# First weight chunk in two halves, U transposed at the start, low parts of the next x ahead of the Gram–Schmidt step

## The chip, the cores and the metric

One core of one Trainium2 chip runs the kernel. The metric is the device time of one execution in microseconds (us). The kernel before takes 129.31 us, the median of three runs (128.94 to 129.53).

## What is computed

There are B = 2 sequences of S = 1024 tokens with H = 256 features. Each sequence has one of E = 8 experts, named by `itok`. Biases, which the kernel keeps, are left out here except where they matter.

```
# first layer, one expert per sequence
h = gelu(x @ Wi[e] + bi[e])              # 256 -> 1024
r = h @ Wo[e] + bo[e] + x                # 1024 -> 256
x = (r - mean) * rsqrt(var + 1e-12) * gamma[e] + beta[e]
# second layer, on the output of the first
U_o, V_o = gram_schmidt(U), gram_schmidt(V)      # 256 x 32 each, 32 columns one after another
basis = U_o @ V_o.T
strength = sigmoid(w2 @ relu(w1 @ mean_tokens(x) + b1) + b2) * sigmoid(score)
response = ((x @ basis) @ basis.T[:, :32]) @ resp_w.T + resp_b + safety_bias
out = x + strength * response
```

## The kernel before

The kernel is written engine by engine, each with an instruction list of its own in program order, and semaphores between them. A wait holds everything that stands behind it on the same engine. Nothing is scheduled by a planner: the code's order is the order.

**Work.** The 2048 tokens are four blocks of 512 (`blk` 0 to 3; blocks 0 and 1 belong to sequence 0). In a block, TensorE multiplies x (transposed, features on the partitions) by Wi in eight "up units" of 128 of the 1024 hidden features each (`up_unit`), ScalarE applies the gelu, and TensorE multiplies by Wo into the two banks `dn0` and `dn1` (`down_half`). Matrices are used as a sum of a high part in reduced precision and a low part with the rest, so that each product is three: high by high, high by low, low by high. The contraction over 256 features has two steps of 128, k = 0 and 1, so one up unit is six matmuls of 512 columns.

**Splitting into parts.** For x, ScalarE copies the transposed x out of the banks `tp0` and `tp1` into `xT_hi` (`tx_evac`, L414), and VectorE subtracts to get `xT_lo` (`tx_rest`, L595). For Wi and Wo, one engine casts (`wi_hi`, `wo_hi`) and VectorE subtracts (`wi_rest`, L599; `wo_rest`, L603). Low parts of the hidden features are `h_lo` (`h_low`, L646).

**Loading.** SyncE issues nearly all transfers, one after another, on one queue. Wi of expert 0 comes in four chunks of 256 hidden features, each 128 x 2 x 256 numbers (L281, semaphores `wi_in`), then Wo as a whole (L287, `wo_in`). Behind chunk 0 stand the second value load and two small transfers for `bi_sb`. Chunk 0 is cast by VectorE (L756), the chunks 1 to 3 by ScalarE (`w0_part`, L472). Up units 0 and 1 use chunk 0; they are `first_units` (L968), a list of twelve matmuls written by hand. VectorE splits Wo in four pieces between the `h_low` of block 0 (L777, L603).

**Gram–Schmidt.** U and V are orthogonalised together on 64 partitions, from their Gram matrix, in 31 steps. A step goes between VectorE and GpSimd: VectorE spreads a row (`gs_spread`, L617), GpSimd computes a factor in four small operations (`gs_factor`, L358 to L364), VectorE eliminates (`gs_eliminate`, L625). `gs_step(i)` is elimination i followed by spreading i + 1. The places of the steps in VectorE's list are fixed by `GS_UNITS` and `GS_DOWNS`. U itself is transposed (`UT`) in `basis_setup`, in the middle of block 0's second `down_half`, beside the transposes of `resp_w`.

**Norm.** The normalisation of block `blk - 1` runs during block `blk`: `ln_gamma` (L693), the reciprocal root on GpSimd (L368), `ln_beta` (L705), and then TensorE transposes the result (`hs_transposes`, L943) inside the second `down_half`.

Of the kernel before, what the change touches and what calls it, by code (L numbers as in the profile page):

```python
# [5 lines left out]
P = 128  # L6
# [34 lines left out]
def cond_seq_kernel(nc, x, itok, score, Wi, bi, Wo, bo, gamma, beta, U, V, safety_bias,  # L41
# [8 lines left out]
    with ExitStack() as ctx:  # L50
# [105 lines left out]
        x_in = [sem(f"x_in{i}") for i in range(NB)]  # L156
        wi_in = [sem(f"wi_in{i}") for i in range(WC + 1)]
# [24 lines left out]
        wi0_hi = sem("wi0_hi")  # L182
        wi0_lo = sem("wi0_lo")
# [77 lines left out]
        def _(sp):  # L261
# [17 lines left out]
            for c in range(WC):  # L279
                cut = slice(c * WCUT, (c + 1) * WCUT)  # L280
                sp.dma_start(wi_raw[:, :, cut], wi_of(0)[:, :, cut]).then_inc(wi_in[c], 16)  # L281
                if c == 0:
                    e += [sp.value_load(idx[0:1, b:b + 1], min_val=0, max_val=E - 1) for b in range(1, B)]
                    for b in range(B):
                        sp.dma_start(bi_sb[b * NI:(b + 1) * NI, :],
                                     bi_rows[bass.ds(e[b] * NI, NI), :]).then_inc(bi_in, 16)
# [119 lines left out]
        def _(act):  # L406
# [98 lines left out]
            tx_evac(0, 1)  # L505
            w0_part(1)
# [3 lines left out]
            for blk in range(NB):  # L510
# [4 lines left out]
                if blk == 0:  # L515
# [16 lines left out]
                    nc.scalar.activation(UT[:], misc[0:R, 0:H], ACT.Copy)  # L532
# [50 lines left out]
        def _(dve):  # L583
# [171 lines left out]
            dve.wait_ge(wi_in[0], 16)  # L755
            v.tensor_copy(wi_cut(wi_hi, 0, 0), wi_raw[:, :, 0:WCUT]).then_inc(wi0_hi0, 1)  # L756
# [4 lines left out]
            dve.wait_ge(wi0_hi0, 1)  # L761
            wi_rest(0, 0, wi0_lo)
# [4 lines left out]
            for blk in range(NB):  # L767
# [41 lines left out]
                elif blk < CB:  # L809
# [4 lines left out]
                    gs_step(gs_at[blk, "down", 0])  # L814
                    for k in range(KH):
                        tx_rest(blk + 1, k)
                    for t in range(TB):
# [97 lines left out]
        def _(pe):  # L915
# [40 lines left out]
            def first_units():  # L956

                hh, hl, lh = (wi_hi, xT_hi), (wi_hi, xT_lo), (wi_lo, xT_hi)
                parts = [(0, 0, hh), (0, 1, hh), (1, 0, hh), (1, 1, hh),
                         (0, 0, hl), (1, 0, hl), (0, 1, hl), (1, 1, hl),  # L960
                         (0, 0, lh), (0, 1, lh), (1, 0, lh), (1, 1, lh)]
                pe.wait_ge(wi0_hi0, 1)
                for n, (it, k, (w, xs)) in enumerate(parts):
                    if it == 0:
                        pe.wait_ge(tx_lo if xs is xT_lo else tx_hi, k + 1)
                    if w is wi_lo:
                        pe.wait_ge(wi0_lo, 1)
                    last = nc.tensor.matmul(unit_bank[it][:], w[:, 0, k, it * P:(it + 1) * P], xs[:, 0, k, :],  # L968
                                            start=(n in (0, 2)), stop=(n in (9, 11)))
                    if n in (9, 11):  # L970
# [133 lines left out]
            def basis_setup():  # L1104
# [4 lines left out]
                for k in range(KH):  # L1109
                    nc.tensor.transpose(misc[0:R, k * P:(k + 1) * P], UV[:, 0, k, :], ident[:])  # L1110
# [147 lines left out]
            x_transposes(0, 1)  # L1258

# [50 lines left out]
```

## Time and profile before

| quantity | value |
|---|---|
| three runs, median (lowest, highest) | 129.31 us (128.94, 129.53) |
| profiled execution, its own time | 128.89 us |
| its span in the trace | 127.2 us |
| mean granted TensorE clock, share of full | 0.975 |

The profiled execution is one more execution, with the profiler on. Its span runs from the first to the last instruction that the trace shows; 1.7 us of the execution's time lie outside it. The trace shows for every instruction its start, its duration, and for an idle stretch of an engine the instruction or transfer that ended it. "PEld" is TensorE loading weights, which goes on beside a matmul before it; a semaphore wait of a matmul is carried by its weight load. "SPq" is the issuing of a transfer by SyncE.

### The profile page before, as it was taken

Reading aid. Unit: us, or ns where it says so; the run is one execution under the profiler, and the core shown is the slowest. Engines: PE = TensorE matmul, PEld = TensorE weight load, DVE = VectorE, ACT = ScalarE, POOL = GpSimd, SP = SyncE. Lnnn points to the kernel's source line nnn. Section 1 sums busy time; section 2 is a strip of 40 time slices with the busy share of each in tenths; the row PEclk is TensorE's granted clock in tenths of the full one; section 3 lists DMA queues with packets and bytes.
Section 4 is the critical chain, followed back from the end, with each engine's and each line's share of the span. In section 5 each row is a group of like instructions: output and inputs, shape, how many; then the busy total and the mean of one; then the engine's idle time right before and its main releaser. Section 6 shows DMA issues by size and latency. Waiting matters only on the chain.

```text
span 127.2 us, 2198 instructions
## 1 busy us (share of the span) xinstructions
PE 120.1 (94%) x638; PEld 98.7 (78%) x638; DVE 85.7 (67%) x281; ACT 78.8 (62%) x178; POOL 69.6 (55%) x153
## 2 busy tenths in 40 slices
PE   4979999999999999999999999999999999999860
PEld 4958888788888888888888888888899759795740
DVE  2376789654446976565699649187856689798580
ACT  4147998096868996729699940577997115426230
POOL 6156657265776557879566669654553031266130
PEclk9999999999999999999999999999999999999955
DMA  2779957994000000000000000000000000006245
GB/s 51 219 204 339 196 160 133 394 348 165 5 0 0 5 0 0 0 0 0 0 0 8 0 0 0 0 0 0 5 0 0 0 0 0 5 30 233 72 138 198
DMA packets 9732, 9.24 MB, mean 73 GB/s; under 512 B 1693, under 2 KB 9463, under 8 KB 9719
## 3 DMA queue, kind: packets, MB, share of 16 engines
q1 hardware_dynamic: 9174, 8.80, 23.6%
q10 hardware_dynamic: 544, 0.30, 0.8%
q8 instruction: 5, 0.08, 0.3%
q14 instruction: 9, 0.07, 0.1%
HBM read 7.00 MB, written 2.10 MB: 72 GB/s over the span
## 4 chain that ended last, share of the span: by engine, by line
PE 88%; DMA 3%; POOL 2%; SPq 2%; issue 1%; DVE 1%; ACT 1%; POOLq 0%; DVEq 0%
PE dn L1064 26%; PE up L1007 19%; PE dn L1030 9%; PE tp L1007 9%; PE misc L1007 4%; PE up L1182 4%; DMA wi_raw<-in_L_cond_Wi 3%; PE up L968 3%; PE tp L943 2%; PE dn L1082 2%; PE tp L928 2%; POOL xr L374 1%; PE misc L1211 1%; PE tp L1242 1%; PE up L1242 1%
## 5 line engine op out<-in xcount | busy, mean ns | idle before, releaser
L358 POOL TENSOR_TENSOR gs_n<-gs_row,half_pos 64x1 f32<-64x1 f32 x32 | 22.3, 697 | 26.9 <-DVE gs_row L617 26.7
L625 DVE SCALAR_TENSOR_TENSOR gs<-gs_row,gs_k,gs 64x32 f32<-64x32 f32 x31 | 7.5, 242 | 22.8 <-POOL gs_k L364 22.6
L363 POOL TENSOR_TENSOR gs_p<-gs_ne,neg_two 64x1 f32<-64x1 f32 x31 | 17.6, 569 | 2.4
L436 ACT ACTIVATE h_hi<-up,biT 128x512 fp32r<-128x512 f32 x20 | 14.0, 700 | 5.7 <-PE up L1007 3.4
L1064 PE MATMUL dn<-h_hi,wo_hi 128*128 128x512 f32 x48 | 15.9, 393 | 0.0
L1064 PE MATMUL dn<-h_hi,wo_lo 128*128 128x512 f32 x48 | 15.8, 393 | 0.0
L1064 PE MATMUL dn<-h_lo,wo_hi 128*128 128x512 f32 x48 | 15.6, 392 | 0.0
L646 DVE TENSOR_TENSOR h_lo<-up,h_hi 128x512 fp32r<-128x512 f32 x20 | 13.6, 679 | 2.2 <-ACT up L438 2.2
L1007 PE MATMUL up<-xT_hi,wi_hi 128*128 128x512 f32 x36 | 14.5, 402 | 0.0
L1007 PE MATMUL up<-xT_lo,wi_hi 128*128 128x512 f32 x36 | 14.0, 390 | 0.0
L438 ACT ACTIVATE up<-up,biT 128x512 f32<-128x512 f32 x20 | 13.3, 667 | 0.0
L368 POOL TENSOR_TENSOR rstd<-ve,half_neg 128x1 f32<-128x1 f32 (+1 forms) x7 | 5.6, 798 | 12.4 <-DVE ve L676 5.4
L362 POOL TENSOR_TENSOR gs_ne<-gs_n,gs_guard 64x1 f32<-64x1 f32 x31 | 9.8, 316 | 2.4
L1007 PE MATMUL up<-xT_hi,wi_lo 128*128 128x512 f32 x36 | 11.1, 390 | 0.0
L428 ACT ACTIVATE hsT<-tp 128x512 f32<-128x512 f32 (+2 forms) x10 | 4.8, 487 | 10.0 <-PE tp L943 10.0
L1064 PEld LDWEIGHTS dn<-h_hi,wo_hi 128*128 128x128 f32 x48 | 9.0, 188 | 1.8
L1064 PEld LDWEIGHTS dn<-h_hi,wo_lo 128*128 128x128 f32 x48 | 9.0, 188 | 1.7
L1064 PEld LDWEIGHTS dn<-h_lo,wo_hi 128*128 128x128 f32 x48 | 8.9, 188 | 1.8
L1030 PE MATMUL dn<-wo_hi,h_lo 128*128 128x256 f32 x32 | 8.7, 303 | 0.0
L1030 PE MATMUL dn<-wo_hi,h_hi 128*128 128x256 f32 x32 | 8.6, 299 | 0.0
L1030 PE MATMUL dn<-wo_lo,h_hi 128*128 128x256 f32 x32 | 8.6, 294 | 0.0
L364 POOL TENSOR_TENSOR gs_k<-gs_p,gs 64x1 f32<-64x1 f32 x31 | 7.1, 228 | 2.4
(188 smaller groups left out, 284.0 us busy)
## 6 DMA issues: line engine op xcount, KB each, us to landing
xr<-in_x SPq DMA_DIRECT2D x4, 512.0 KB, 8.4
wo_raw<-in_L_cond_Wo SPq DMA_DIRECT2D x2, 1024.0 KB, 8.1
out<-xr SPq DMA_DIRECT2D x6, 256.0 KB, 2.3
wi_raw<-in_L_cond_Wi SPq DMA_DIRECT2D x4, 256.0 KB, 3.6
wi_raw<-in_L_cond_Wi SPq DMA_DIRECT2D x1, 1024.0 KB, 6.3
gb<-in_L_cond_gamma SPq DMA_DIRECT2D x2, 128.0 KB, 4.8
gb<-in_L_cond_beta SPq DMA_DIRECT2D x2, 128.0 KB, 6.2
out<-xr ACTq DMA_DIRECT2D x1, 256.0 KB, 2.6
```

What stands on the lines that cost most here:

```text
L358: finish(g.tensor_tensor(gs_n[:, i:i + 1], d, half_pos[0:2 * R, :], ALU.pow), norms_in if last else pool_seq)
L362: finish(g.tensor_tensor(gs_ne[:, i:i + 1], gs_n[:, i:i + 1], gs_guard[:, i:i + 1], ALU.add))
L363: finish(g.tensor_tensor(gs_p[:, i:i + 1], gs_ne[:, i:i + 1], neg_two[0:2 * R, :], ALU.pow))
L364: finish(g.tensor_tensor(gs_k[:, i:i + 1], gs_p[:, i:i + 1], gs[:, i:i + 1], ALU.mult), f_done)
L368: finish(g.tensor_tensor(rstd[:, d:d + n], ve[:, d:d + n], half_neg[:, 0:n], ALU.pow), rstd_done, n)
L436: nc.scalar.activation(h_hi[:, it, :], unit_bank[it][:], ACT.Gelu, bias=bias)\
L438: nc.scalar.activation(unit_bank[it][:], unit_bank[it][:], ACT.Gelu, bias=bias)\
L625: v.scalar_tensor_tensor(out=gs[:, cols], in0=gs_row[:, i % 2, cols], scalar=gs_k[:, i:i + 1], in1=gs[:, cols], op0=ALU.mult, op1=ALU.subt ...
L646: v.tensor_tensor(h_lo[:, u % NI, :], unit_bank[u % NI][:], h_hi[:, u % NI, :].bitcast(F32), ALU.subtract).then_inc(hlo_done, 1)
L1007: last = nc.tensor.matmul(unit_bank[it][:], w[:, b, k, cut], xs[:, s, k, :], start=(n == 0), stop=(n == len(order) - 1))
L1030: last = nc.tensor.matmul(dn[d % 2][:, 0:H], h[:, k, cut], w[:, b, k, :], start=False, stop=(n == len(order) - 1))
L1064: last = nc.tensor.matmul(dn[half][:], w[:, b, k, cut], h[:, k, :], start=(n == 0), stop=(n == len(order) - 1))
```

## The change

Four things are altered.

1. Chunk 0 of Wi is fetched by two transfers of 128 x 256 numbers, k = 0 and k = 1, with a semaphore each, and VectorE casts and subtracts it in two halves. `wi0_hi0` counts to 2, and the subtraction of k = 0 has a semaphore of its own, `wi0_lo0`.
2. `first_units` goes by k: the k = 0 matmuls of both units stand ahead of the k = 1 matmuls.
3. The two transposes of U leave `basis_setup` and stand at the start, behind those of x, into the free right half of `dn1`; ScalarE's copy `UT` stands behind the two `tx_evac(0, ...)`.
4. In blocks 1 and 2, `tx_rest(blk + 1, k)` for both k stands ahead of the Gram–Schmidt step that it stood behind.

```diff
             for c in range(WC):
                 cut = slice(c * WCUT, (c + 1) * WCUT)
-                sp.dma_start(wi_raw[:, :, cut], wi_of(0)[:, :, cut]).then_inc(wi_in[c], 16)
-                if c == 0:
+                if c > 0:
+                    sp.dma_start(wi_raw[:, :, cut], wi_of(0)[:, :, cut]).then_inc(wi_in[c], 16)
+                else:
+                    for k in range(KH):
+                        sp.dma_start(wi_raw[:, k, cut], wi_of(0)[:, k, cut]).then_inc(wi0_k_in[k], 16)
...
             tx_evac(0, 0)
             tx_evac(0, 1)
+            act.wait_ge(gram_pe, 2)
+            nc.scalar.activation(UT[:], dn[1][0:R, H:2 * H], ACT.Copy)
             w0_part(1)
...
                     act.wait_ge(setup_pe, 3)
-                    nc.scalar.activation(UT[:], misc[0:R, 0:H], ACT.Copy)
                     nc.scalar.activation(rwT[:], misc[0:R, H:2 * H], ACT.Copy).then_inc(setup_act, 1)
...
-            dve.wait_ge(wi_in[0], 16)
-            v.tensor_copy(wi_cut(wi_hi, 0, 0), wi_raw[:, :, 0:WCUT]).then_inc(wi0_hi0, 1)
+            for k in range(KH):
+                dve.wait_ge(wi0_k_in[k], 16)
+                v.tensor_copy(wi_hi[:, 0, k, 0:WCUT], wi_raw[:, k, 0:WCUT]).then_inc(wi0_hi0, 1)
             gs_spread(0)
 
             tx_rest(0, 0)
             tx_rest(0, 1)
-            dve.wait_ge(wi0_hi0, 1)
-            wi_rest(0, 0, wi0_lo)
+            dve.wait_ge(wi0_hi0, KH)
+            for k in range(KH):
+                v.tensor_tensor(wi_lo[:, 0, k, 0:WCUT], wi_raw[:, k, 0:WCUT],
+                                wi_hi[:, 0, k, 0:WCUT].bitcast(F32), ALU.subtract)\
+                 .then_inc(wi0_lo0 if k < KH - 1 else wi0_lo, 1)
             gs_step(0)
...
-                    gs_step(gs_at[blk, "down", 0])
                     for k in range(KH):
                         tx_rest(blk + 1, k)
+                    gs_step(gs_at[blk, "down", 0])
...
-                parts = [(0, 0, hh), (0, 1, hh), (1, 0, hh), (1, 1, hh),
+                parts = [(0, 0, hh), (1, 0, hh), (0, 1, hh), (1, 1, hh),
                          (0, 0, hl), (1, 0, hl), (0, 1, hl), (1, 1, hl),
-                         (0, 0, lh), (0, 1, lh), (1, 0, lh), (1, 1, lh)]
-                pe.wait_ge(wi0_hi0, 1)
+                         (0, 0, lh), (1, 0, lh), (0, 1, lh), (1, 1, lh)]
                 for n, (it, k, (w, xs)) in enumerate(parts):
+                    if w is wi_hi:
+                        pe.wait_ge(wi0_hi0, k + 1)
                     if it == 0:
                         pe.wait_ge(tx_lo if xs is xT_lo else tx_hi, k + 1)
                     if w is wi_lo:
-                        pe.wait_ge(wi0_lo, 1)
+                        pe.wait_ge(wi0_lo0 if k < KH - 1 else wi0_lo, 1)
...
-                for k in range(KH):
-                    nc.tensor.transpose(misc[0:R, k * P:(k + 1) * P], UV[:, 0, k, :], ident[:])
                 for k in range(KH):
                     last = nc.tensor.transpose(misc[0:R, H + k * P:H + (k + 1) * P],
                                                rw[:, k, :], ident[:])
...
             x_transposes(0, 1)
+            for k in range(KH):
+                last = nc.tensor.transpose(dn[1][0:R, H + k * P:H + (k + 1) * P], UV[:, 0, k, :], ident[:])
+            last.then_inc(gram_pe, 1)
```

TensorE, from the last transposes of x to the end of `first_units`, before:

```order
L928 MATMUL tp1<-ident,xr 128x128 x3
L968 MATMUL up0<-xT_hi,wi_hi 128x512 [waits tx_hi,wi0_hi0]
L968 MATMUL up0<-xT_hi,wi_hi 128x512 [waits tx_hi]
L968 MATMUL up1<-xT_hi,wi_hi 128x512 x2
L974 MATMUL misc<-ident,bi_sb 128x16 [waits bi_in]
```

And the same place of the changed kernel:

```order
L938 MATMUL tp1<-ident,xr 128x128 x3
L1269 MATMUL dn1<-ident,UV 32x128 x2
L979 MATMUL up0<-xT_hi,wi_hi 128x512 [waits tx_hi,wi0_hi0]
L979 MATMUL up1<-xT_hi,wi_hi 128x512 [waits wi0_hi0]
L979 MATMUL up0<-xT_hi,wi_hi 128x512 [waits tx_hi,wi0_hi0]
L979 MATMUL up1<-xT_hi,wi_hi 128x512 [waits wi0_hi0]
L985 MATMUL misc<-ident,bi_sb 128x16 [waits bi_in]
```

The transposes of U come in between, and the second matmul is now one for unit 1 (`up1`), which needs only the k = 0 halves of x and of the weights.

SyncE's list from the first chunk of Wi to Wo, in the changed kernel (before, the first two DMA rows were one, `wi_raw<-in_L_cond_Wi 128x2x256`; ISA rows compute addresses):

```order
L287 ISA
L287 DMA wi_raw<-in_L_cond_Wi 128x256
L287 ISA
L287 DMA wi_raw<-in_L_cond_Wi 128x256
L288 TENSOR_LOAD idx
L288 ISA x2
L290 ISA
L290 DMA bi_sb<-in_L_cond_bi 8x128
```

All that follows in this list, the chunks 1 to 3 and Wo among them, stands one issue later than before.

VectorE in block 1 (and alike in block 2), before:

```order
L672 TENSOR_SCALAR ve<-sq_sum 128x4 [waits sq_done]
L625 SCALAR_TENSOR_TENSOR gs<-gs_row,gs_k,gs 64x32 [waits row_done,f_done]
L617 STREAM_SHUFFLE gs_row<-gs 64x48 [waits gsu_done]
L595 TENSOR_TENSOR xT_lo<-tp,xT_hi 128x512 [waits tx_hi] x2
L705 SCALAR_TENSOR_TENSOR xr<-xr,rstd,gb 128x256 [waits rstd_done,y_done] x4
```

And in the changed kernel:

```order
L678 TENSOR_SCALAR ve<-sq_sum 128x4 [waits sq_done]
L601 TENSOR_TENSOR xT_lo<-tp,xT_hi 128x512 [waits tx_hi] x2
L631 SCALAR_TENSOR_TENSOR gs<-gs_row,gs_k,gs 64x32 [waits row_done,f_done]
L623 STREAM_SHUFFLE gs_row<-gs 64x48 [waits gsu_done]
L711 SCALAR_TENSOR_TENSOR xr<-xr,rstd,gb 128x256 [waits rstd_done,y_done] x4
```

The two subtractions for the next x now stand ahead of the elimination that waits for GpSimd (`f_done`), and only the elimination and the spreading stand between them and `ln_beta`.

## Rows read from the trace of the kernel before

**Rows 1.** The page: its first line, and the chain that ended last by engine

```profile
span 127.2 us, 2198 instructions
...
PE 88%; DMA 3%; POOL 2%; SPq 2%; issue 1%; DVE 1%; ACT 1%; POOLq 0%; DVEq 0%
```

**Rows 2.** The same chain in order of time: start us, us, what

```profile
3.20 3.52 DMA wi_raw<-in_L_cond_Wi
...
29.25 0.22 PE misc L1110 x2
...
114.50 0.70 ACT scaled L501
115.33 1.28 POOL xr L374
```

**Rows 3.** Timeline of PE, 4.9 to 8.6: start us, us, instruction, [idle before <-what ended it]

```profile
5.94 0.66 PE L928 MATMUL tp<-ident,xr 128*128 128x128 f32 x4
7.30 1.19 PE L968 MATMUL up<-xT_hi,wi_hi 128*128 128x512 f32 x4 [0.70 <-DVE wi_hi L756]
```

**Rows 4.** Timeline of DVE, 4.9 to 11

```profile
6.18 0.17 DVE L753 COPY gs<-dn 64x32 f32<-64x32 f32 x1
6.82 0.43 DVE L756 CAST wi_hi<-wi_raw 128x512 fp32r<-128x512 f32 x1 [0.47 <-DMA wi_raw<-in_L_cond_Wi]
...
7.17 0.21 DVE L617 STREAM_SHUFFLE gs_row<-gs 64x64 f32<-64x64 f32 x1
7.30 1.27 DVE L595 TENSOR_TENSOR xT_lo<-tp,xT_hi 128x512 fp32r<-128x512 f32 x2
...
9.88 0.24 DVE L625 SCALAR_TENSOR_TENSOR gs<-gs_row,gs_k,gs 64x32 f32<-64x32 f32 x1 [0.71 <-POOL gs_k L364]
...
10.30 0.68 DVE L599 TENSOR_TENSOR wi_lo<-wi_raw,wi_hi 128x512 fp32r<-128x512 f32 x1
```

**Rows 5.** Timeline of ACT, 4.9 to 12

```profile
6.64 0.60 ACT L414 ACTIVATE xT_hi<-tp 128x512 fp32r<-128x512 f32 x1 [0.24 <-PE tp L928]
8.41 0.63 ACT L472 ACTIVATE wi_hi<-wi_raw 128x512 fp32r<-128x512 f32 x1 [1.18 <-DMA wi_raw<-in_L_cond_Wi]
```

**Rows 6.** Timeline of PE's weight loads, 10.9 to 11.1

```profile
11.03 0.19 PEld L1007 LDWEIGHTS up<-xT_hi,wi_lo 128*128 128x128 f32 x1
```

**Rows 7.** Timeline of SyncE's issues, 5 to 8

```profile
5.41 1.54 SPq L281 DMA_DIRECT2D wi_raw<-in_L_cond_Wi  x3
7.14 0.37 SPq L287 DMA_DIRECT2D wo_raw<-in_L_cond_Wo  x1
```

**Rows 8.** Busy time by stretch; the last three columns: granted clock, DMA share, GB/s

```profile
5.50:6.50 1.00, 1.00 (x15) 0.65 (x13) 0.28 (x2) 0.60 (x1) 0.00 (x0) 1.00 0.21 37
6.50:8.00 1.50, 0.80 (x4) 0.61 (x4) 1.18 (x5) 0.60 (x1) 0.46 (x1) 1.00 0.89 270
...
12.40:15.20 2.80, 2.80 (x14) 2.33 (x13) 2.14 (x6) 2.80 (x6) 1.96 (x4) 1.00 1.05 190
```

**Rows 9.** Timeline of DVE, 14 to 34

```profile
13.98 0.67 DVE L599 TENSOR_TENSOR wi_lo<-wi_raw,wi_hi 128x512 fp32r<-128x512 f32 x1
15.21 0.43 DVE L777 CAST wo_hi<-wo_raw 128x512 fp32r<-128x512 f32 x1 [0.56 <-DMA wo_raw<-in_L_cond_Wo]
...
22.01 0.67 DVE L646 TENSOR_TENSOR h_lo<-up,h_hi 128x512 fp32r<-128x512 f32 x1
```

**Rows 10.** Timeline of PE's weight loads, 22.7 to 22.9

```profile
22.79 0.19 PEld L1064 LDWEIGHTS dn<-h_lo,wo_hi 128*128 128x128 f32 x1
```

**Rows 11.** Timeline of DVE, 42 to 58

```profile
52.31 0.24 DVE L625 SCALAR_TENSOR_TENSOR gs<-gs_row,gs_k,gs 64x32 f32<-64x32 f32 x1 [1.51 <-POOL gs_k L364]
...
53.91 1.66 DVE L705 SCALAR_TENSOR_TENSOR xr<-xr,rstd,gb 128x256 f32<-128x256 f32 x4
```

**Rows 12.** Timeline of POOL, 52 to 54

```profile
52.41 1.04 POOL L368 TENSOR_TENSOR rstd<-ve,half_neg 128x4 f32<-128x4 f32 x1
```

**Rows 13.** Timeline of PE's weight loads, 55.5 to 55.9

```profile
55.62 0.42 PEld L943 LDWEIGHTS tp<-ident,xr 128*128 128x128 f32 x4 [0.24 <-DVE xr L705]
```

More of the change, by code:

```diff
@@ L156, in cond_seq_kernel @@
         x_in = [sem(f"x_in{i}") for i in range(NB)]
+        wi0_k_in = [sem(f"wi0_k{k}_in") for k in range(KH)]
         wi_in = [sem(f"wi_in{i}") for i in range(WC + 1)]
@@ L182, in cond_seq_kernel @@
         wi0_hi = sem("wi0_hi")
+        wi0_lo0 = sem("wi0_lo0")
         wi0_lo = sem("wi0_lo")
@@ L966, in first_units @@
                     if w is wi_lo:
-                        pe.wait_ge(wi0_lo, 1)
+                        pe.wait_ge(wi0_lo0 if k < KH - 1 else wi0_lo, 1)
                     last = nc.tensor.matmul(unit_bank[it][:], w[:, 0, k, it * P:(it + 1) * P], xs[:, 0, k, :],
-                                            start=(n in (0, 2)), stop=(n in (9, 11)))
-                    if n in (9, 11):
+                                            start=(n in (0, 1)), stop=(n in (10, 11)))
+                    if n in (10, 11):
                         last.then_inc(up_done, 1)
```

## The prediction

> **What bounds the kernel now.** I read the chain that ended last first, as shares by engine: 88% of the 127.2 us is TensorE [rows 1]. Its order of time says where it is not TensorE: the head, where it follows the transfer of weight chunk 0, issued at 3.20 and landed at 3.20 + 3.52 = 6.72, and the tail, where it goes over ScalarE and GpSimd at 114.50 and 115.33 [rows 2]. The tail hangs on a matmul of TensorE, so what TensorE gains before 114 us moves the end by as much. Between the head and the tail there is no stretch in that chain in which TensorE stands still for another engine. So two things can shorten the kernel: an earlier first matmul, and fewer instructions on TensorE. And one can lengthen it: a producer that comes later than TensorE wants it. The timelines of the single engines tell how near the producers are.
>
> TensorE ends the transposes of x at 5.94 + 0.66 = 6.60 and starts the first matmul with weights at 7.30; VectorE's cast ended the wait [rows 3]. That cast began at 6.82, 0.10 after the landing, having waited 0.47 for the transfer, and took 0.43 [rows 4]. The second half of x was ready at 6.64 + 0.60 = 7.24 [rows 5], so the k = 1 matmuls could not have started much before 7.30 in any case.
>
> **The change, the head.** VectorE is free at 6.18 + 0.17 = 6.35 [rows 4]. If the k = 0 half has landed by then, its cast (between the 0.17 of the small copy and the 0.43 of the whole; I take 0.30, the middle) ends at 6.65. TensorE meanwhile makes the two transposes of U, 0.22 by the chain's row of the same two [rows 2], to 6.82. So k = 0 of both units can start at 6.82, 0.48 ahead of 7.30, and k = 1 follows after two matmuls, about 0.3 each by 1.19 for four [rows 3], at some 7.4, when x and the second cast are there. Gain at the first matmul: 0.48; bounds 0 (the halves land together at 6.72 or later, and the transposes are hidden by 0.70 of idle time) and 0.48.
>
> What is late next. Up unit 2 needs the low part of chunk 1. Its subtraction ended at 10.30 + 0.68 = 10.98, and TensorE's weight load for it is at 11.03 [rows 4, 6]: it is just in time now. It stands behind Gram–Schmidt step 0, for which VectorE waited 0.71 on GpSimd, and that began with the spreading at 7.17, behind the cast [rows 4]. This chain moves only as the end of the second cast does: if the k = 1 half lands at 6.72 like the whole, the second cast starts at 6.82 and saves 0.13 (0.43 − 0.30); if it lands by 6.5, both casts run from 6.35 and the saving is about 0.35. The k = 1 half is issued about 0.58 later (below), so it may land later too, and then the saving turns to a loss of as much. Of the 0.48, 0.13 to 0.35 are left at 11 us. The two halves of `wi_lo` cost one more instruction's fixed part, at most the 0.17 of a small copy [rows 4], beside the wait of 0.71 for GpSimd, so nothing.
>
> **The change, the queue.** SyncE issues every transfer itself. Three chunk issues take 1.54 [rows 7]; the last of them is 0.37 to 0.40 long, as Wo's 0.37 in the same rows, so one comes every (1.54 − 0.37) / 2 = 0.58. The added transfer pushes all behind it by up to 0.58: the `bi_sb` pair, chunks 1 to 3, Wo, x of block 1 and the rest. Can the transfers absorb it? The 16 DMA engines are 0.21 busy from 5.50 to 6.50 and 0.89 busy from 6.50, which is 1.1 after the issue of chunk 1 at 5.41 [rows 7, 8]. The queue is empty and waits for the issue. From there on it is full up to Wo's landing (1.05 in the last stretch), so what starts late ends late. Chunk 1 has cover: it landed before 8.41, ScalarE had waited 1.18 for it [rows 5], and with 0.58 its cast ends at 9.62, ahead of the 10.30 at which VectorE takes it [rows 4]. The copy `UT` on ScalarE, 0.4 or so, falls into the same 1.18. Wo has none. VectorE was done with its work at 13.98 + 0.67 = 14.65 and stood 0.56 until Wo came at 15.21 [rows 9]. From there it is busy up to `h_lo` of the last unit, which ends at 22.01 + 0.67 = 22.68, and TensorE loads the weights for the matmul that needs it at 22.79 [rows 9, 10]. A semaphore takes 0.05 (10.98 to 11.03), and since weight loads run ahead of their matmuls I allow 0.06 more, a guess; so the slack is about 0.12. Whatever TensorE gained in the head, at 22.8 us it stands where Wo's landing puts it: at most 0.56 earlier if Wo comes earlier, and later by Wo's delay less 0.12.
>
> Wo's delay is the term that the trace does not show. It lies between 0 (the transfers of that stretch run at 190 GB/s against 270 before [rows 8], so something other than the start can set the end) and 0.58. I take the middle, 0.29. TensorE is then 0.29 − 0.12 = 0.17 later at 22.8.
>
> The Trainium skill (DMA: Bandwidth & Descriptors, Rules for kernel authors) advises against splitting: coalesce small transfers, and two transfers to halves of the partitions share the same 16 engines and save nothing. By that rule the first half brings no bandwidth and the second costs an issue; the head gain would be 0. The trace neither bears it out nor refutes it, since no transfer of this kernel is split by k; [rows 8] only show that the engines have room at that moment.
>
> **The change, transposes of U.** They leave TensorE's dense stretch: −0.22 [rows 2]. In the head they lie in idle time, except if k = 0 is ready before 6.82.
>
> **The change, `tx_rest` first.** In block 1 VectorE waits 1.51 for GpSimd's factor up to 52.31; the two subtractions are 1.27 long (as in the head) and fit in [rows 4, 11]. `ln_beta` started at 53.91; now it can start when the reciprocal root is there, 52.41 + 1.04 = 53.45, so 0.4 earlier, and ends at 55.17 in place of 55.57. TensorE's transposes waited 0.24 for it at 55.62, where the matmul before still ran [rows 12, 13], so this frees about 0.04 and, more, room for TensorE to come 0.3 to 0.4 earlier. Without this edit any gain before would have ended here. The Gram–Schmidt chain keeps its time, since the waiting step starts when GpSimd is done, as before. In block 2 the rows are alike.
>
> **The sum.** +0.17 (Wo) − 0.22 (U) − 0.04 (`ln_beta`) = −0.09. The profiled execution took 128.89, so 128.8; it lies 0.4 below the median of 129.31, and against that the forecast is 129.2. About 0.5%, 0.65 us, is what a measurement of this kernel can tell from no change.
>
> **The rivals.**
> - *Wo is not delayed, and the head gain survives* (0.28). The DMA engines take up the shift, Wo lands at 14.65 to 15.2. Then 0.13 to 0.35 remain at 11, and with 0.22 and 0.04 the gain is 0.4 to 0.6: 128.8. For it: the low rate of the last stretch; against it: the empty queue at 5.5 to 6.5. Some 0.15 of the 0.28 reaches beyond 0.65.
> - *Wo is delayed by the whole issue or more* (0.22). VectorE starts on Wo at 15.79, `h_lo` ends at 23.26, TensorE is 0.46 later, with the other terms +0.2: 129.5. It is slower than before by over 0.65 from a delay of about 1.0 on (1.0 − 0.12 − 0.26 = 0.62), at which Wo lands at 16.2: 129.95. That needs contention on top of the shift, of which the 1.05 busy engines at 190 GB/s are a hint.
> - *The halves bring nothing* (0.10): the k = 0 half lands with the other or after 6.8; the head gain is 0, VectorE's second cast is at most 0.13 ahead or some tenths late, and what is left is −0.26 plus Wo's shift: 129.2, the same time by another way, and up to 0.3 slower if the second half comes 0.58 late.
>
> **How the numbers follow.** The likeliest case, Wo late by 0.1 to 0.5, has 0.40 and gives 129.2, 129.0 to 129.4. The range takes in the first rival down to −0.6 and the second up to +0.4, and the spread of the median of few runs: 128.6 to 129.8. Faster by over 0.5% comes from the first rival and from the spread: 0.2. Slower by over 0.5% from the second: 0.08. The rest, 0.72, is within 0.5%.
>
> **What the profile of the changed kernel would show.** The head: the first matmul with weights at 6.8 to 6.9 and `gs_spread` at about 7.0 are right; at 7.3 the split brought nothing. The queue: chunk 1 issued at about 6.0, Wo at 7.7, and the DMA share near 0.2 lasting to 7.1. Wo: the cast L777's start against 15.21 is the term on which the sum rests, and the weight load behind `h_lo` of the last unit against 22.79 is TensorE's position. U: one pair of transposes instead of two in block 0's second half. `ln_beta`: it starts with the reciprocal root, and its wait before the transposes is gone. The prediction is wrong if Wo lands earlier than before, if up unit 2 stalls by tenths at 11 us, or if GpSimd's factors, which take longer beside VectorE's work, move the low parts of chunk 1.

## The result and the profile after

The changed kernel takes 128.75 us, the median of 22 runs (128.07 to 129.10); the kernel before, in 22 runs of its own, 129.14 us (128.58 to 129.89). The ratio is 0.9963, with a 95% interval of 0.9947 to 0.9978: 0.5 us faster at the ratio, 0.39 us by the medians. That is inside the range, and below the 0.5% that the prediction called noticeable; but it is a gain clear of noise, four to five times the forecast of −0.09. It stands over executions that are not alike, as the last section shows.

The profiled execution after took 128.82 us. The page's first line, and the chain that ended last by engine (to [rows 1]):

```profile
span 127.1 us, 2206 instructions
...
PE 91%; DVE 2%; POOL 2%; issue 1%; ACT 1%; POOLq 0%
```

The transfer of chunk 0, 3% of the chain before, is gone from it. The head now hangs on TensorE itself. Its timeline (start us, us, instruction, to [rows 3]):

```profile
5.60 1.06 PE L938 MATMUL tp<-ident,xr 128*128 128x128 f32 x4
...
6.93 0.66 PE L938 MATMUL tp<-ident,xr 128*128 128x128 f32 x4
7.42 0.38 PE L1269 MATMUL dn<-ident,UV 128*32 128x128 f32 x2
7.73 1.35 PE L979 MATMUL up<-xT_hi,wi_hi 128*128 128x512 f32 x4
```

The first matmul with weights stands at 7.73, later than the 7.30 of before and about 0.9 later than I forecast, although the kernel is faster. The first row says why: four transposes of x take 1.06 and start at 5.60. In the profiled execution of before the same four stand in this row:

```profile
5.16 0.60 PE L928 MATMUL tp<-ident,xr 128*128 128x128 f32 x4
```

So the two executions differ in something that the change does not touch: TensorE gets fast later in the one than in the other (last section). The two heads can't be compared row by row. What can be compared is how long TensorE takes from the input that it waited for last, and the experiments below give that for several kernels. VectorE in the changed kernel (to [rows 4]):

```profile
7.07 0.18 DVE L758 COPY gram<-dn 64x32 f32<-64x32 f32 x1 [2.91 <-PE dn L1264]
7.17 0.17 DVE L759 COPY gs<-dn 64x32 f32<-64x32 f32 x1
7.38 0.49 DVE L763 CAST wi_hi<-wi_raw 128x256 fp32r<-128x256 f32 x2
...
10.58 0.24 DVE L631 SCALAR_TENSOR_TENSOR gs<-gs_row,gs_k,gs 64x32 f32<-64x32 f32 x1 [0.71 <-POOL gs_k L369]
```

The casts no longer wait for a transfer. They wait for the Gram copies, which wait 2.91 for TensorE. Two halves take 0.49 together against 0.43 for one. ScalarE (to [rows 5]):

```profile
7.62 0.60 ACT L419 ACTIVATE xT_hi<-tp 128x512 fp32r<-128x512 f32 x1 [0.34 <-PE tp L938]
8.12 0.36 ACT L512 ACTIVATE UT<-dn 32x256 f32<-32x256 f32 x1
8.95 0.63 ACT L477 ACTIVATE wi_hi<-wi_raw 128x512 fp32r<-128x512 f32 x1 [0.47 <-DMA wi_raw<-in_L_cond_Wi]
```

x for k = 1 is ready at 7.62 + 0.60 = 8.22, long after the casts (7.87). It ends last in this head. The copy `UT` fits before chunk 1, as forecast. SyncE's issues (to [rows 7]), and VectorE's first cast of Wo and the weight load behind the last `h_lo` (to [rows 9, 10]):

```profile
3.20 0.91 SPq L287 DMA_DIRECT2D wi_raw<-in_L_cond_Wi  x2
...
5.92 1.56 SPq L284 DMA_DIRECT2D wi_raw<-in_L_cond_Wi  x3
7.67 0.37 SPq L292 DMA_DIRECT2D wo_raw<-in_L_cond_Wo  x1
```

```profile
15.66 0.43 DVE L787 CAST wo_hi<-wo_raw 128x512 fp32r<-128x512 f32 x1 [0.20 <-DMA wo_raw<-in_L_cond_Wo]
...
22.47 0.68 DVE L652 TENSOR_TENSOR h_lo<-up,h_hi 128x512 fp32r<-128x512 f32 x1
```

```profile
23.44 0.19 PEld L1075 LDWEIGHTS dn<-h_lo,wo_hi 128*128 128x128 f32 x1
```

Wo is issued 0.53 later and its cast starts 0.45 later, but `h_lo` ends at 23.15, 0.29 ahead of its weight load. TensorE does not wait for it. (The fourth cast of Wo, which the prediction leaves out, is needed earlier; see `e_x_first_warm7`.) In block 1 (to [rows 11, 12]):

```profile
51.25 1.27 DVE L601 TENSOR_TENSOR xT_lo<-tp,xT_hi 128x512 fp32r<-128x512 f32 x2
52.84 0.24 DVE L631 SCALAR_TENSOR_TENSOR gs<-gs_row,gs_k,gs 64x32 f32<-64x32 f32 x1 [0.32 <-POOL gs_k L369]
...
54.09 1.67 DVE L711 SCALAR_TENSOR_TENSOR xr<-xr,rstd,gb 128x256 f32<-128x256 f32 x4 [0.76 <-POOL rstd L373]
```

The subtractions fill 1.27 of the wait for GpSimd, 0.32 of it is left, and `ln_beta` starts with the reciprocal root, as forecast. The eight transposes behind it take 0.87 in the chain of after and 0.91 in that of before: the 0.04 of the sum.

The ends of the two profiled executions differ too. Busy time by stretch, before and then after (the last three columns are granted clock, DMA share, GB/s):

```profile
122.00:127.00 5.00, 0.90 (x3) 0.29 (x1) 1.71 (x4) 0.27 (x1) 1.26 (x1) 0.50 0.64 213
```

```profile
122.00:127.00 5.00, 0.54 (x3) 0.19 (x1) 2.06 (x5) 0.46 (x2) 1.27 (x1) 0.93 0.63 211
```

TensorE's granted clock was at half, the lower of its two levels (1.2 and 2.4 GHz), in the last stretch of before and at nearly full in that of after. From the 34 matmuls of block 1's second `down_half` (a landmark used below) to TensorE's last matmul, before takes 74.95 (48.06 to 123.01) and after 74.73 (48.49 to 123.22). So 0.22 of what the head had lost came back there. Another 0.32 came back behind TensorE's last matmul, 4.17 to the end of the span in before and 3.85 in after: 0.20 up to the issue of the last transfer, since that matmul and what follows it ran late at the lower clock, and the rest in that transfer itself.

### The end of the kernel

The last transfer of `out` by SyncE takes these times from issue to landing:

| SyncE's list | us from issue to landing |
|---|---|
| as before: `before`, `before_again`, `e_u_only`, `e_tx_only`, `e_order_only`, `e_no_split`, `e_act_queue`, `e_x_first_warm7_whole` | 2.62, 2.82, 3.00, 2.80, 3.01, 2.68, 3.01, 2.80 |
| with the added transfer: after, `e_split_only`, `e_wo_late`, `e_warm7`, `e_x_first`, `e_x_first_warm7` | 2.51, 2.34, 2.54, 2.52, 2.54, 2.53 |

The two groups do not overlap, and the prediction has no term for this. The transfer queues show a difference that goes with it. From 124 to 127 us, in `e_u_only` and then in `e_split_only` (packets, MB, share of the 16 DMA engines; then KB and median us to landing):

```profile
q10 hardware_dynamic: 272, 0.26, 25.6%
q14 instruction: 1, 0.01, 0.8%
...
out<-xr SPq DMA_DIRECT2D x1, 128.0 KB, 3.0
```

```profile
q10 hardware_dynamic: 272, 0.26, 25.1%
...
out<-xr SPq DMA_DIRECT2D x1, 128.0 KB, 2.3
```

"instruction" is a transfer that loads the program's own instructions: one packet of 8 KB, which keeps a DMA engine for 0.31 to 0.40. In all eight traces of the first group one starts 0.38 to 0.76 behind the last issue of `out`. In all six of the second none starts after 122.8. With it, the last eight or so packets of the kernel come one at a time, 0.04 apart, as from one DMA engine that is behind the others; without it, all end together. A transfer has landed when its last packet has, so the end comes 0.3 to 0.5 earlier: 4.35 in `e_u_only` and `e_order_only` from TensorE's last matmul to the end of the span, against 3.85 in after, with the clock at full up to that matmul in all three.

So the added transfer of the split saves time at the other end of the kernel, by where the loading of instructions falls. `e_act_queue`, which has the same two halves but issues the second from ScalarE, still has the load at 124.72 and a last transfer of 3.01: it goes with SyncE's list and not with the halves. No run moves only this, and which engine's instructions they are the traces don't say.

### The profile page after: what moved, and what is told of

Read it like the earlier page. It is cut to its first block, busy times and chain, and to the rows that moved or that the text cites. A ratio compares the mean times of both kernels' runs of the same rounds, so it can differ in the third digit from the quotient of the medians.

```text
span 127.1 us, 2206 instructions
## 1 busy us (share of the span) xinstructions
PE 120.4 (95%) x638; PEld 98.8 (78%) x638; DVE 86.0 (68%) x283; ACT 78.9 (62%) x178; POOL 67.1 (53%) x153
## 4 chain that ended last, share of the span: by engine, by line
PE 91%; DVE 2%; POOL 2%; issue 1%; ACT 1%; POOLq 0%
PE dn L1075 26%; PE up L1018 19%; PE dn L1041 9%; PE tp L1018 9%; PE misc L1018 4%; PE up L1191 3%; PE up L930 3%; PE tp L938 3%; PE up L979 3%; PE tp L953 2%; PE dn L1093 2%; DVE xr L734 2%; POOL xr L379 1%; PE misc L1220 1%; PE up L1251 1%
## 5 line engine op out<-in xcount | busy, mean ns | idle before, releaser
L711 DVE SCALAR_TENSOR_TENSOR xr<-xr,rstd,gb 128x256 f32<-128x256 f32 x15 | 6.8, 505 | 2.6 <-POOL rstd L373 2.6
L367 POOL TENSOR_TENSOR gs_ne<-gs_n,gs_guard 64x1 f32<-64x1 f32 x31 | 7.2, 232 | 2.4
```

The costliest lines, as they stand in the source:

```text
L367: finish(g.tensor_tensor(gs_ne[:, i:i + 1], gs_n[:, i:i + 1], gs_guard[:, i:i + 1], ALU.add))
L711: v.scalar_tensor_tensor(out=o, in0=xr[:, d, :], scalar=rstd[:, d:d + 1], in1=gb[:, d // TPS, 1, :], op0=ALU.mult, op1=ALU.add)\
```

## Experiments

### One edit at a time, against the kernel before

`e_u_only` has only the transposes of U moved.

```diff
             x_transposes(0, 1)
+            for k in range(KH):
+                last = nc.tensor.transpose(dn[1][0:R, H + k * P:H + (k + 1) * P], UV[:, 0, k, :], ident[:])
+            last.then_inc(gram_pe, 1)
```

> The kernel before with only the two transposes of U and their copy moved to the head. If TensorE's dense stretch ends the kernel and the head has idle time for them, 0.2 us faster (ratio 0.998). If the moved transposes now stand on the path in the head, 0.0. In the trace the pair of transposes at about 29 us is gone and TensorE's lead over before grows by 0.2 there.

Measured: 128.97 us, ratio 0.9989 (0.9961 to 1.0017).

`e_tx_only` has only `tx_rest` ahead of the Gram step.

```diff
-                    gs_step(gs_at[blk, "down", 0])
                     for k in range(KH):
                         tx_rest(blk + 1, k)
+                    gs_step(gs_at[blk, "down", 0])
```

> The kernel before with only the subtractions for the next x ahead of the Gram step in blocks 1 and 2. My theory: 0.04 us at most, so no change (ratio 0.9995 to 1.0), since no matmul waits for it. Rival: ln_beta is a real bound in most executions, then 0.1 to 0.3 us faster.

Measured: 129.33 us, ratio 1.0011 (0.9977 to 1.0045).

`e_split_only` has the halves and the matmuls by k, and neither of the other edits.

```diff
-            dve.wait_ge(wi_in[0], 16)
-            v.tensor_copy(wi_cut(wi_hi, 0, 0), wi_raw[:, :, 0:WCUT]).then_inc(wi0_hi0, 1)
+            for k in range(KH):
+                dve.wait_ge(wi0_k_in[k], 16)
+                v.tensor_copy(wi_hi[:, 0, k, 0:WCUT], wi_raw[:, k, 0:WCUT]).then_inc(wi0_hi0, 1)
```

> Only the chunk in two halves and the matmuls by k. My theory (gain in the head eaten by Wo's delay of one issue): 0 to 0.2 us slower, ratio 1.000 to 1.0015. Rival (the head gain survives): 0.1 to 0.35 us faster, ratio 0.997 to 0.999.

Measured: 128.69 us, ratio 0.9970 (0.9938 to 1.0001).

`e_order_only` has only the list of matmuls reordered.

```diff
-                parts = [(0, 0, hh), (0, 1, hh), (1, 0, hh), (1, 1, hh),
+                parts = [(0, 0, hh), (1, 0, hh), (0, 1, hh), (1, 1, hh),
```

> The kernel before with only the twelve matmuls of the first two units reordered by k, chunk 0 still in one transfer and one cast. Where the profiled execution of before stands for all, nothing can be gained: x k = 1 (7.24) and the cast (7.25) are ready together, so 0.0. Rival: where TensorE's transposes come late, as in the profiled execution after (0.21 apart instead of 0.11), x k = 1 is the later one and the two k = 0 matmuls fill its wait: then 0.1 to 0.3 us faster, without any split.

Measured: 129.19 us, ratio 1.0009 (0.9979 to 1.0039).

None of the four intervals excludes 1. The times alone place no edit; the point estimates lean to the halves with the order by k, and to U. The traces say more, since TensorE is dense from the first units on, so that the place of a late, named piece tells what came before it. I use the start of the 34 matmuls of block 1's second `down_half` in the chain: 48.06 before.

### The kernel before again, and the head

`before_again` is the kernel before with no edit at all.

> The kernel before itself, against itself: ratio 1.000, and one more trace of it. The trace tells whether the head of the first one (transposes of x 0.11 apart, the cast waiting for the transfer) is the usual one. I now expect it is not: in the traces of four later kernels the transposes come 0.21 apart at first and the cast waits for the Gram copies, so first matmul with weights at 7.1 to 7.6 rather than set by the landing.

Measured: 129.45 us, ratio 1.0017 (0.9995 to 1.0039); so a ratio within 0.2% of 1 with this many runs is no effect. Its profiled execution has the same first transposes as the changed kernel's. TensorE and ScalarE:

```profile
5.60 1.06 PE L928 MATMUL tp<-ident,xr 128*128 128x128 f32 x4
6.59 0.44 PE L1255 MATMUL dn<-UV 128*32 128x32 f32 x8
6.96 0.90 PE L928 MATMUL tp<-ident,xr 128*128 128x128 f32 x4
7.88 0.49 PE L968 MATMUL up<-xT_hi,wi_hi 128*128 128x512 f32 x1
8.54 0.96 PE L968 MATMUL up<-xT_hi,wi_hi 128*128 128x512 f32 x3 [0.17 <-ACT xT_hi L414]
```

```profile
7.89 0.60 ACT L414 ACTIVATE xT_hi<-tp 128x512 fp32r<-128x512 f32 x1 [0.60 <-PE tp L928]
```

This is the wait that the changed kernel fills. The first matmul (unit 0, k = 0) starts at 7.88, and the second, unit 0 with k = 1, stands until 8.54, because x for k = 1 leaves ScalarE at 8.49. In the changed kernel unit 1 with k = 0 goes in between. With the same first transposes the 34 matmuls start here (before again, then after):

```profile
49.06 7.74 PE dn L1064 x34
```

```profile
48.49 7.75 PE dn L1075 x34
```

That is 0.57 earlier. But 0.27 of it is no edit's: x for k = 1 is ready at 8.22 in after and at 8.49 here, since the second four transposes of x took 0.66 there and 0.90 here. Another 0.22 are U (below). What the order by k brings has to be counted from the moment at which x for k = 1 is ready. In seven traces with the head as in before or after it is the last input to be ready and the chain shows what follows. They give, up to the first matmul of up unit 3 in the chain:

| kernel | x for k = 1 ready | up unit 3 | between |
|---|---|---|---|
| `before_again`, old order | 8.49 | 13.06 | 4.57 |
| `e_u_only`, old order | 7.84 | 12.42 | 4.58 |
| `e_tx_only`, old order | 7.42 | 12.00 | 4.58 |
| `e_order_only`, by k | 7.89 | 12.29 | 4.40 |
| `e_split_only`, by k, halves | 7.57 | 12.03 | 4.46 |
| `e_act_queue`, by k, halves | 8.03 | 12.48 | 4.45 |
| after, by k, halves | 8.22 | 12.69 | 4.47 |

The order by k is worth 0.18 in such an execution, and the halves take 0.06 of it back; the 4.40 of the order alone is from one trace. U makes no difference here: `e_split_only` has the transposes of U where they were.

### Without the split

`e_no_split` is the changed kernel with chunk 0 in one transfer and one cast; U, order and `tx_rest` as in the changed kernel.

```diff
-                    for k in range(KH):
-                        sp.dma_start(wi_raw[:, k, cut], wi_of(0)[:, k, cut]).then_inc(wi0_k_in[k], 16)
+                    sp.dma_start(wi_raw[:, :, cut], wi_of(0)[:, :, cut]).then_inc(wi_in[c], 16)
```

> The changed kernel without the split: chunk 0 in one transfer and one cast, but the matmuls by k, U at the head and the x subtractions first. If the split itself brings the head gain: 0.2 to 0.3 us slower than the changed kernel, ratio to before 0.998 to 0.9985 (U alone). Rival (the k = 1 half of x from ScalarE ends last in the head, so the order by k is what helps): like the changed kernel, 0.996 to 0.997.

Measured: 128.83 us, ratio 0.9973 (0.9950 to 0.9997), beside 0.9963 with the split: the intervals overlap almost wholly. Its profiled execution is of the other kind, with the first transposes of before. TensorE, and the chain:

```profile
5.17 0.60 PE L929 MATMUL tp<-ident,xr 128*128 128x128 f32 x4
...
7.33 1.21 PE L969 MATMUL up<-xT_hi,wi_hi 128*128 128x512 f32 x4 [0.50 <-DVE wi_hi L757]
```

```profile
47.90 7.75 PE dn L1065 x34
```

Against the 48.06 of before this is 0.16 earlier, with a first matmul 0.03 later. In this kind of execution the cast ends last (7.28 here, 7.25 before), up unit 3 starts 4.84 and 4.81 behind it, so the order by k brings nothing, and U brings the 0.2.

### The queue

`e_wo_late` delays the issue of Wo by two spare transfers.

```diff
+            for s in range(2):
+                sp.dma_start(spare[:, s, :], itok.rearrange("(a n) -> a n", a=1)).then_inc(spare_in, 16)
             sp.dma_start(wo_raw[:], wo_of(0)).then_inc(wo_in[0], 16)
```

> The changed kernel with two spare 8-byte transfers issued between chunk 3 of Wi and Wo, which shift the issue of Wo and all behind it by some 0.8 us. My prediction's theory (VectorE's work on Wo sets TensorE's position at 23 us, slack about 0.1): 0.5 to 0.7 us slower than the changed kernel, so ratio to before 1.001 to 1.002. Rival (the slack is 0.4 to 0.5, as in the trace of the changed kernel): 0.3 us slower than the changed kernel, ratio 0.999. If Wo's landing does not follow its issue: no change, 0.9963.

Measured: 128.79 us, ratio 0.9959 (0.9936 to 0.9981), as the changed kernel. SyncE and VectorE:

```profile
8.35 0.41 SPq L296 DMA_DIRECT2D wo_raw<-in_L_cond_Wo  x1
```

```profile
15.63 0.43 DVE L792 CAST wo_hi<-wo_raw 128x512 fp32r<-128x512 f32 x1 [0.48 <-DMA wo_raw<-in_L_cond_Wo]
```

Wo was issued 0.68 later than in the changed kernel and its cast started at the same time (15.63, 15.66). Here the landing did not follow the issue. By the median the last of the expectations held and the first two fell. But the trace shows a cost elsewhere:

```profile
27.07 2.20 ACT L460 ACTIVATE wi_hi<-wi_raw 128x512 fp32r<-128x512 f32 x4 [4.76 <-DMA wi_raw<-in_L_cond_Wi]
```

```profile
29.78 0.38 PE L1126 MATMUL misc<-ident,rw 128*32 128x128 f32 x2 [0.24 <-ACT boT L539]
```

Wi of the second expert stands behind Wo in SyncE's list. It was issued at 19.55 and landed at 27.05, in after at 18.25 and 23.88. ScalarE's casts of it then held up the copies that the transposes of `resp_w` need: TensorE came to these 4.11 behind the start of `gate_setup`, against 3.72 in after, so 0.39 later. The whole execution was no slower than after's because its head was 0.35 earlier. This is one trace, and not all of it need come from the spare transfers: in `e_x_first_warm7` the same transfer was issued at 19.50 and landed at 25.58, early enough. A later queue may cost time, but not at the place where I had put it.

`e_act_queue` lets ScalarE issue the k = 1 half.

```diff
+            act.wait_ge(idx_in, 16)
+            e0 = act.value_load(idx[0:1, 0:1], min_val=0, max_val=E - 1)
+            wi_k1 = Wi_rows[bass.ds(e0 * H, H), :].rearrange("(k p) i -> p k i", p=P)[:, 1, 0:WCUT]
+            act.dma_start(wi_raw[:, 1, 0:WCUT], wi_k1).then_inc(wi0_k_in[1], 16)
```

> The changed kernel with the k = 1 half of chunk 0 issued by ScalarE, which reads the expert number itself, so that SyncE issues nothing more than before. If the added issue on SyncE costs (Wo and all behind it late), this is 0.1 to 0.3 us faster than the changed kernel, ratio to before 0.994 to 0.996. Rival (Wo has slack, the queue costs nothing): like the changed kernel, 0.9963, or slower if ScalarE's own read delays the copy of x.

Measured: 128.85 us, ratio 0.9962 (0.9937 to 0.9986): the queue's shift costs nothing on balance that this measurement shows. Wo was issued at 7.12 here. But this kernel also lacks the earlier end, so a small cost of the shift may hide in the comparison.

### Taking the head's own bound away

`e_warm7` has seven warming matmuls in place of nine.

```diff
-        WARM = 9
+        WARM = 7
```

> The changed kernel with seven warming matmuls at the start instead of nine. In the traces so far x of block 0 has landed at 4.7 to 4.8 while the warming matmuls run to 5.2 to 5.6. If the head is set by TensorE's transposes of x and ScalarE's copies behind them, two fewer give 0.2 to 0.5 us: 0.2 us or more faster than the changed kernel, ratio to before 0.993 to 0.995. Rival (transfer or cast of chunk 0 sets the head): like the changed kernel, 0.9963. Against both: if fewer warming matmuls leave TensorE at 0.21 per transpose for longer, slower by some tenths.

Measured: 128.64 us, ratio 0.9949 (0.9917 to 0.9980), 0.1 us by the medians below the changed kernel and not clear of it.

`e_x_first` moves both halves of x ahead of the Gram matmuls, the casts ahead of the Gram copies, and chunk 1's low part ahead of Gram step 0.

```diff
-            pe.wait_ge(uv_in, 32)
...
             x_transposes(0, 1)
+            pe.wait_ge(uv_in, 32)
...
-            gs_step(0)
             dve.wait_ge(wi0_hi, 1)
             wi_rest(0, 1, wi0_lo)
+            gs_step(0)
```

> The changed kernel with the k = 1 transposes of x ahead of the Gram matmuls on TensorE, the two casts of chunk 0 ahead of the Gram copies on VectorE, and the low part of chunk 1 ahead of Gram step 0. If x k = 1 out of ScalarE ends last in the head, it comes 0.25 to 0.4 us earlier: ratio to before 0.993 to 0.995. Rival (Wo's landing at about 15.2 sets TensorE's position at 23 us): like the changed kernel, 0.9963.

Measured: 128.76 us, ratio 0.9952 (0.9920 to 0.9984), not to be told from the changed kernel either.

`e_x_first_warm7` is both.

```diff
-        WARM = 9
+        WARM = 7
...
             x_transposes(0, 1)
+            pe.wait_ge(uv_in, 32)
```

> Both of the last two. If each takes its part of the same chain (transposes of x), 0.5 to 0.9 us faster than the changed kernel as far as it is not stopped by VectorE's work on Wo: the h_lo of the last unit ends at 22.6 to 23.1 in the traces so far and TensorE wants it at 23.0 to 23.7, so at most about 0.5 us are there to take: ratio 0.992 to 0.994. If the bound is elsewhere: 0.996.

Measured: 128.40 us, ratio 0.9936 (0.9915 to 0.9958), the fastest kernel of the study by its median; its interval overlaps that of the changed kernel (0.9947 to 0.9978) by 0.0011. TensorE, VectorE and the weight loads in it:

```profile
4.74 1.60 PE L938 MATMUL tp<-ident,xr 128*128 128x128 f32 x8
...
6.67 1.17 PE L979 MATMUL up<-xT_hi,wi_hi 128*128 128x512 f32 x4
```

```profile
5.68 0.29 DVE L759 CAST wi_hi<-wi_raw 128x256 fp32r<-128x256 f32 x1 [1.54 <-DMA wi_raw<-in_L_cond_Wi]
6.64 0.29 DVE L759 CAST wi_hi<-wi_raw 128x256 fp32r<-128x256 f32 x1 [0.66 <-DMA wi_raw<-in_L_cond_Wi]
...
15.44 0.43 DVE L787 CAST wo_hi<-wo_raw 128x512 fp32r<-128x512 f32 x1 [0.91 <-DMA wo_raw<-in_L_cond_Wo]
...
22.24 0.68 DVE L652 TENSOR_TENSOR h_lo<-up,h_hi 128x512 fp32r<-128x512 f32 x1
```

```profile
22.97 0.19 PEld L1075 LDWEIGHTS dn<-h_lo,wo_hi 128*128 128x128 f32 x1 [0.15 <-DVE h_lo L652]
```

TensorE starts 1.06 earlier than in the profiled execution after (6.67 against 7.73). At the weight load behind the last `h_lo` (22.97 against 23.44) 0.47 of that are left. The wait for that `h_lo` itself is short, 0.11. Most was lost before, at the seventh matmul of the first `down_half`. TensorE and VectorE there, and then TensorE in after:

```profile
18.32 1.52 PE L1075 MATMUL dn<-h_hi,wo_hi 128*128 128x512 f32 x6
20.06 0.47 PE L1075 MATMUL dn<-h_hi,wo_hi 128*128 128x512 f32 x1 [0.22 <-ACT h_hi L441]
```

```profile
19.51 0.41 DVE L787 CAST wo_hi<-wo_raw 128x512 fp32r<-128x512 f32 x1
```

```profile
19.36 1.75 PE L1075 MATMUL dn<-h_hi,wo_hi 128*128 128x512 f32 x7
```

The seventh matmul needs the fourth quarter of Wo, whose cast ended at 19.92; its weight load starts at 20.03. The profile names ScalarE's `h_hi`, but the one that this matmul needs was done at 18.90. In `e_warm7` and `e_x_first` the load starts 0.11 behind this cast too (20.20 and 20.31, 20.42 and 20.53). From the first matmul of `down_half` to the transposes of the next x, TensorE takes 1.59 in after, 2.05 here, 2.04 in `e_warm7` and 1.90 in `e_x_first`. So Wo's landing does bound TensorE once the head is fast enough, but through the fourth cast, 3 us ahead of the `h_lo` that the prediction named.

`e_x_first_warm7_whole` is the same with chunk 0 whole, based on `e_no_split`.

```diff
-            for k in range(KH):
-                dve.wait_ge(wi0_k_in[k], 16)
+            dve.wait_ge(wi_in[0], 16)
```

> The same with chunk 0 in one transfer and one cast. Here the cast no longer waits for the Gram copies, so this is the head in which a split could pay: if the k = 0 half lands earlier by some tenths, this is 0.1 to 0.3 us slower than the kernel with the halves. Rival (x out of ScalarE still ends last): the same within 0.1 us.

Measured: 128.44 us, ratio 0.9948 (0.9923 to 0.9973); 0.04 us beside its partner's median. The cast is free of the Gram copies here, and in the partner's trace the halves came 0.96 apart (5.68 and 6.64); still halving brings nothing measurable. The traces show that this is a balance and not the absence of an effect: the whole chunk has Wo at 14.31 in place of 15.41, does not wait at the fourth cast, and has its 34 matmuls at 47.85 in place of 47.95 although it started 0.43 later (7.10); the halves have the shorter last transfer, 2.53 in place of 2.80. These are single traces.

The landing of Wo in all traces: with Wo issued at 7.12 to 7.15, 15.19, 15.19, 13.76, 14.47, 15.16, 15.11, 15.27 and 14.31 (`before`, `before_again`, `e_tx_only`, `e_order_only`, `e_u_only`, `e_no_split`, `e_act_queue`, the whole chunk), mean 14.81; with the added issue, at 7.67 to 7.69, 15.64, 14.15, 15.69, 15.88 and 15.41 (after, `e_split_only`, `e_warm7`, `e_x_first`, `e_x_first_warm7`), mean 15.35; and 15.61 in `e_wo_late`. VectorE did not always stand waiting for it: in `before_again`, `e_tx_only`, `e_order_only`, `e_split_only` and the whole chunk it had other work up to the first cast.

## Why the prediction came out as it did

**The class and the range were right, the likeliest time was not the best of those named.** 128.75 lies in 128.6 to 129.8 and within 0.5% of before. But the first rival, with 128.8, has a time nearer to the result than the forecast of −0.09. That it comes so near is in part luck: it had neither the order's gain nor that of the end.

**U: right.** −0.22 was taken from the chain. `e_no_split` stands 0.16 earlier than before with a first matmul 0.03 later, and the table of the head shows that nothing there paid for it. `e_u_only`'s time alone doesn't show it.

**`tx_rest`: right.** 0.04 forecast; 1.0011 (0.9977 to 1.0045) measured, and the rows of block 1 show the filled wait, `ln_beta` set by the reciprocal root and 0.04 less for the transposes.

**The head: a small gain, by another mechanism.** The prediction took the cast and the transfer of chunk 0 as what ends last, from one execution in which the cast's end (7.25) and x for k = 1 (7.24) were 0.01 apart. It used x only as a limit. In twelve of the fourteen traces, all but this one and `e_no_split`'s, x for k = 1 ends last. There the order by k is worth 0.18 and the halves cost 0.06 again. The halving as such has no gain in the head that showed. `e_order_only` alone, at 1.0009 (0.9979 to 1.0039), did not show the order's gain as a time.

**The queue: the step that failed.** It is the sentence "Whatever TensorE gained in the head, at 22.8 us it stands where Wo's landing puts it". The delay itself was undersized rather than wrong: 0.29 taken, 0.54 between the two means of the landing, though single landings scatter over more than 1 us and `e_wo_late`, issued 0.68 later still, landed at 15.61. What was wrong is the slack, 0.12 from one trace. In the changed kernel's it was 0.29, with Wo's cast later by 0.45, because TensorE itself was later. The term of +0.17 measured about 0 in the changed kernel. The path was wrong too: where Wo does hold TensorE, it does so through the fourth cast at 20 us.

**The end: a term that the sum lacks.** The added issue was counted only as a cost. At the end of the kernel it takes an instruction load out of the last transfer, 0.3 to 0.5 us. It is the largest single effect of the change in the traces. U 0.22, `ln_beta` 0.04, the order less the halves 0.12 where x ends last, and the end's 0.3 to 0.5 make 0.7 to 0.9 in such an execution, and 0.6 to 0.8 where the cast ends last. The medians give 0.39 and the ratio 0.5; why they give less, the last section says as far as it is known.

**The Trainium skill's rule** (DMA: Bandwidth & Descriptors, Rules for kernel authors) is that two transfers to the two halves of the partitions are not worth it, since both use the same DMA engines. Here each half has all partitions, and the first did land earlier (its cast started at 5.68, the second's at 6.64 in one trace); the head's time did not follow, which agrees with the rule's advice. The shorter end is another matter, of which the rule says nothing.

**Two slips in the working change nothing.** From 53.91 to 53.45 is 0.46 and not 0.4, so `ln_beta` would have ended at 55.11; and a delay of Wo by 1.0 gives +0.62, just under the 0.65 that it was said to pass.

**Rival 2 fell** (129.5), since Wo's delay was hidden; **rival 3** was right that the halves bring nothing in the head, and missed the order and the end.

## What to carry to other kernels

Where several producers end within a tenth of each other in one trace, another execution may have another of them last: take a second trace before a slack of 0.1 us carries a term of the sum. When work is ordered by what becomes ready first (here both units' k = 0 before any k = 1), it gains in the executions in which the second input is late, and in the others nothing showed either way. A bound that does not bind yet is still worth naming, with the first instruction that needs it and not the last: Wo took back 0.46 as soon as the head was 1 us faster. And an edit at the start can move the time at the end: compare the last transfers of two traces, and the instruction loads beside them, before the whole difference is put down to the place that was edited.

## What had not been expected of the hardware

The same transposes of x, four of 128 columns, take 0.60 in one execution and 1.06 in another, of kernels with the same instructions up to there. The view of busy time by stretch does not show why. Stretch 4.40 to 6.00, before and then after:

```profile
4.40:6.00 1.60, 1.60 (x20) 1.39 (x20) 0.00 (x0) 0.20 (x1) 0.00 (x0) 1.00 0.61 163
```

```profile
4.40:6.00 1.60, 1.60 (x9) 1.60 (x9) 0.00 (x0) 0.00 (x0) 0.00 (x0) 1.00 0.56 154
```

Both say 1.00, yet TensorE ran 20 and 9 matmuls. The 1.00 is no measurement here: the traces hold no record of the clock before 4.67 in the one and before 6.84 in the other, and where there is none the view takes nothing off. At these instants the records begin, at the upper level (2.4 GHz), and TensorE's pace changes with them. In before (4.67) the transposes at 5.16 are fast. In after (6.84) those at 5.60 are slow and those at 6.93 fast. In `before_again` (7.49) those at 5.60 are slow and the next four, at 6.96, still take 0.90. TensorE had been busy without a break since 1.59 in all three. In the eleven traces with nine warming matmuls the instant lies at 4.67 and 7.49 (the same kernel twice), 4.69, 5.06, 5.38, 5.94, 6.02, 6.04, 6.29, 6.60 and 6.84. This moves x for k = 1: it is ready at 7.24 in the first trace of before and at 8.49 in the second. The clock falls back to the lower level (1.2 GHz) near the end, at 120.73 in before, 123.55 in `before_again` and 126.31 in after.

It also bears on the times. The mean granted clock was taken in every execution of the experiments, and the kernel before splits by it:

| mean granted clock | kernel before, 35 executions beside the first four experiments |
|---|---|
| under 0.981 | 14, median 128.78 |
| 0.981 to 0.987 | 4, median 129.63 |
| 0.988 and more | 17, median 129.49 |

In the other two sets of before (35 and 29) the medians are 128.81 and 128.88 for the first row and 129.50 and 129.49 for the last. The difference between the rows, 0.7, is larger than what any single edit brought, so a median of 12 executions depends on how many fell into each. `e_order_only` had none of its twelve in the first row. Executions with 0.988 or more alone have these medians, against 129.49 to 129.50 for before: `before_again` 129.45 (8 executions), `e_tx_only` 129.35 (6), `e_order_only` 128.94 (6), `e_u_only` 128.91 (7), `e_no_split` 128.83 (8), `e_act_queue` 128.81 (6), `e_wo_late` 128.74 (4), `e_split_only` 128.71 (4) and the changed kernel 128.64 (13). The two kernels that should stand with before do, and the changed kernel gains 0.85, about the sum of the terms above. This is a sorting after the fact, with few executions in most rows, the rows overlap (the first holds times up to 129.23, the last from 128.58), and an edit can itself move the mean clock of an execution. The changed kernel had one of 22 executions in the first row; the clocks of the 22 of before beside it are not known. So it is likely but not shown that the ratio of 0.9963 understates the change for this reason.
